# Sine and cosine of the position phases, made in the feed-forward stage and read back from memory in the position stage

## The edit

The eight operations that turn `ppT` (the phases, transposed) into `pc` and `ps` (cosine and sine, bf16) leave the unit of the position stage. They are put, as `pt_unit`, into the feed-forward stage, 8 units after the layernorm of each chunk, with two sets of buffers, and their results are stored in two tensors in memory. A unit of the position stage then loads `pc` and `ps` (bf16, 128 KB each) where it loaded `pp` (float32, 256 KB). The arithmetic is the same.

```diff
--- before.py
+++ after.py
@@ -261,6 +261,8 @@
     din("bb2", [1, 2])
     din("bo1a", [1, D])
 
+    dint("pc_sp", [NC, 128, S], BF16)
+    dint("ps_sp", [NC, 128, S], BF16)
     dint("q_sp", [NPAIR, 128, S], BF16)
     dint("k_sp", [NPAIR, 128, S], BF16)
     dint("v_sp", [NT, 128, H * 65], BF16)
@@ -740,9 +742,56 @@
     C1 = 0.044715
     C2 = 0.7978845608028654
 
+    ppb = alloc("pt_pp", [128, 2, 512], F32)
+    ptA = alloc("pt_A", [128, 2, 512], F32)
+    ptB = alloc("pt_B", [128, 2, 512], F32)
+    pcb = alloc("pt_pc", [128, 2, 512], BF16)
+    psb = alloc("pt_ps", [128, 2, 512], BF16)
+    pc_sp, ps_sp = T["pc_sp"], T["ps_sp"]
+
+    def pt_unit(u):
+        w, Dc = u // 8, u % 8
+        W = 512 * w
+        p = u % 2
+        sch.op("sync", (lambda Dc=Dc, W=W, p=p: lambda s: s.dma_start(
+            out=ppb[:, p, :],
+            in_=T["ppT"][Dc * 128:(Dc + 1) * 128, W:W + 512]))(),
+            reads=[T["ppT"]], writes=[f"ptpp{p}"], dma=True, tag="pt_l")
+        sch.op("gpsimd", (lambda p=p: lambda g: g.tensor_scalar(
+            ptA[:, p, :], ppb[:, p, :], 1.0 / TWO_PI, MAGIC,
+            ALU.mult, ALU.add))(),
+            reads=[f"ptpp{p}"], writes=[f"ptA{p}"], tag="pt_rr1")
+        sch.op("vector", (lambda p=p: lambda v: v.tensor_scalar_add(
+            ptA[:, p, :], ptA[:, p, :], -MAGIC))(),
+            reads=[f"ptA{p}"], writes=[f"ptA{p}"], tag="pt_rr3")
+        sch.op("vector", (lambda p=p: lambda v: v.scalar_tensor_tensor(
+            ptB[:, p, :], ptA[:, p, :], -TWO_PI, ppb[:, p, :],
+            ALU.mult, ALU.add))(),
+            reads=[f"ptA{p}", f"ptpp{p}"], writes=[f"ptB{p}"], tag="pt_rr4")
+        sch.op("scalar", (lambda p=p: lambda sc: sc.activation(
+            psb[:, p, :], ptB[:, p, :], AF.Sin))(),
+            reads=[f"ptB{p}"], writes=[f"ptps{p}"], tag="pt_sin")
+        sch.op("scalar", (lambda p=p: lambda sc: sc.activation(
+            ptA[:, p, :], ptB[:, p, :], AF.Sin, scale=0.5))(),
+            reads=[f"ptB{p}"], writes=[f"ptA{p}"], tag="pt_sin2")
+        sch.op("scalar", (lambda p=p: lambda sc: sc.activation(
+            ptA[:, p, :], ptA[:, p, :], AF.Square))(),
+            reads=[f"ptA{p}"], writes=[f"ptA{p}"], tag="pt_sq")
+        sch.op("gpsimd", (lambda p=p: lambda g: g.tensor_scalar(
+            pcb[:, p, :], ptA[:, p, :], -2.0, 1.0, ALU.mult, ALU.add))(),
+            reads=[f"ptA{p}"], writes=[f"ptpc{p}"], tag="pt_cos")
+        sch.op("sync", (lambda Dc=Dc, W=W, p=p: lambda s: s.dma_start(
+            out=pc_sp[Dc][:, W:W + 512], in_=pcb[:, p, :]))(),
+            reads=[f"ptpc{p}"], writes=["pcsp"], dma=True, tag="pt_st")
+        sch.op("sync", (lambda Dc=Dc, W=W, p=p: lambda s: s.dma_start(
+            out=ps_sp[Dc][:, W:W + 512], in_=psb[:, p, :]))(),
+            reads=[f"ptps{p}"], writes=["pssp"], dma=True, tag="pt_st")
+
     for c8 in range(8):
         emit_ln_chunk(st, xin_name, x_in, c8, xt, stats, lnt, psT, ln_ch,
                       nslot=4)
+        for u in range(c8 * 8, c8 * 8 + 8):
+            pt_unit(u)
         for rc in range(2):
             def p_fn(te, rc=rc):
                 for i in range(NC):
@@ -873,9 +922,9 @@
     ks = alloc("a_ks", [128, 513], BF16)
     tl = {nm: alloc("a_" + nm, [128, 512],
                     BF16 if nm in ("pc", "ps", "kvg") else F32)
-          for nm in ["pp", "A", "B", "C", "pc", "ps", "kvg",
+          for nm in ["A", "B", "C", "pc", "ps", "kvg",
                      "a1", "a2", "a3", "a4"]}
-    TK = {"pp": "tpp", "A": "tA", "B": "tB", "C": "tC", "pc": "tpc",
+    TK = {"A": "tA", "B": "tB", "C": "tC", "pc": "tpc",
           "ps": "tps", "kvg": "tkvg", "a1": "ta1", "a2": "ta2",
           "a3": "ta3", "a4": "ta4"}
     blend = alloc("a_blend", [128, NC, 512], BF16)
@@ -1109,9 +1158,11 @@
         lnk = f"lnw{wp}"
         lnv = lnv_for(wp)
         sch.op(SY, (lambda Dc=Dc, W=W: lambda s: s.dma_start(
-            out=tl["pp"][:, :],
-            in_=T["ppT"][Dc * 128:(Dc + 1) * 128, W:W + 512]))(),
-            reads=[T["ppT"]], writes=["tpp"], dma=True, tag="a_ppl")
+            out=tl["pc"][:, :], in_=T["pc_sp"][Dc][:, W:W + 512]))(),
+            reads=[T["pc_sp"]], writes=["tpc"], dma=True, tag="a_pcl")
+        sch.op(SY, (lambda Dc=Dc, W=W: lambda s: s.dma_start(
+            out=tl["ps"][:, :], in_=T["ps_sp"][Dc][:, W:W + 512]))(),
+            reads=[T["ps_sp"]], writes=["tps"], dma=True, tag="a_psl")
 
         def proj(te, wsb, boff, ps, Dc, lnv=lnv):
             for i in range(NC):
@@ -1158,30 +1209,6 @@
         sch.op(GP, lambda v: v.tensor_scalar(kc[:, 1:513], tl["A"][:, :],
                                             -2.0, 1.0, ALU.mult, ALU.add),
                reads=["tA"], writes=["kcm"], tag="a_kcos")
-        sch.op(GP, lambda v: v.tensor_scalar(tl["A"][:, :],
-                                            tl["pp"][:, :],
-                                            1.0 / TWO_PI, MAGIC,
-                                            ALU.mult, ALU.add),
-               reads=["tpp"], writes=["tA"], tag="a_rr1")
-        sch.op(V, lambda v: v.tensor_scalar_add(tl["A"][:, :],
-                                                tl["A"][:, :], -MAGIC),
-               reads=["tA"], writes=["tA"], tag="a_rr3")
-        sch.op(V, lambda v: v.scalar_tensor_tensor(
-            tl["B"][:, :], tl["A"][:, :], -TWO_PI, tl["pp"][:, :],
-            ALU.mult, ALU.add),
-            reads=["tA", "tpp"], writes=["tB"], tag="a_rr4")
-        sch.op(SC, lambda sc: sc.activation(tl["ps"][:, :], tl["B"][:, :],
-                                            AF.Sin),
-               reads=["tB"], writes=["tps"], tag="a_psin")
-        sch.op(SC, lambda sc: sc.activation(tl["A"][:, :], tl["B"][:, :],
-                                            AF.Sin, scale=0.5),
-               reads=["tB"], writes=["tA"], tag="a_psin2")
-        sch.op(SC, lambda sc: sc.activation(tl["A"][:, :], tl["A"][:, :],
-                                            AF.Square),
-               reads=["tA"], writes=["tA"], tag="a_psq")
-        sch.op(GP, lambda v: v.tensor_scalar(tl["pc"][:, :], tl["A"][:, :],
-                                            -2.0, 1.0, ALU.mult, ALU.add),
-               reads=["tA"], writes=["tpc"], tag="a_pcos")
         sch.op(V, (lambda pv=pv, pvk=pvk: lambda v: v.tensor_mul(
             tl["a1"][:, :], tl["pc"][:, :], pv[:, :]))(),
                reads=["tpc", pvk], writes=["ta1"], tag="a_m1")
```

## What the kernel has to compute

```python
x = x + attn0(layernorm(x))
# feed-forward stage of layer 0 ("l0f")
P = x_ln @ U1;  H = gelu(P @ V1 + b1);  Q = H @ U2;  x = x + Q @ V2 + b2
# position stage of layer 1 ("l1a"), x_ln = layernorm(x)
pp = pos_phases[:L]                      # an input, the same for every sequence
pos_cos, pos_sin = cos(pp), sin(pp)      # 4096 x 1024
pos_values = x_ln @ Wpv + bpv
pos_mem_cos = cumsum(pos_cos * pos_values)
pos_mem_sin = cumsum(pos_sin * pos_values)
pos_ret = (pos_cos * pos_mem_cos + pos_sin * pos_mem_sin) / sqrt(D)
key_ph = tanh(x_ln @ Wk + bk) * pi       # cos and sin of it as well
...
x = x + attn1_ffn(layernorm(x))
```

## Baseline

| | us |
|---|---|
| time before, median of 2 runs | 13,585.1 |
| the profiled execution's own time | 13,579.6 |
| its span on the slowest core | 13,578.1 |
| TensorE busy | 7,548.2 (56%) |
| ScalarE busy | 4,954.7 (36%) |
| VectorE busy | 4,395.5 (32%) |
| GpSimd busy | 819.9 (6%) |
| units of the position stage, first to last load | 4,933.9 to 8,649.3 |
| tanh of the feed-forward stage, first to last | 3,475.6 to 4,743.7 |

### Profiler output for the unedited kernel

One profiled execution on the slowest core, in us unless ns is written; L12 is line 12 of the kernel. 1 busy time (PEld: TensorE's weight loads), 2 busy tenths in 40 slices (PEclk: granted clock), 3 DMA queues, 4 the chain that ended last, 5 costly groups with the idle time before them and its releaser, 6 DMA issues.

```text
span 13578.1 us, 101440 instructions; the slowest of 8 cores (13541.1 to 13578.1 us)
## 1 busy us (share of the span) xinstructions
PE 7548.2 (56%) x24608; PEld 1999.1 (15%) x24608; DVE 4395.5 (32%) x8452; ACT 4954.7 (36%) x7694; POOL 819.9 (6%) x895
## 2 busy tenths in 40 slices
PE   5666666553445533333333333267898887798443
PEld 2211111111011111111111110022111111111111
DVE  3322222221444413333333333333343333343211
ACT  0155555440222211111111111102776666676322
POOL 0000000000000011112111212200000000000000
PEclk8777777776555566666666666687555555555666
DMA  2200000003100030000000000121000000000111
GB/s 82 71 14 14 13 14 13 23 26 114 27 25 25 25 59 8 22 23 9 19 23 20 10 21 17 35 74 60 13 1 13 13 13 13 13 1 13 45 47 48
DMA packets 237121, 380.19 MB, mean 28 GB/s; under 512 B 85493, under 2 KB 148997, under 8 KB 232198
## 3 DMA queue, kind: packets, MB, share of 16 engines
q1 hardware_dynamic: 213398, 335.88, 7.5%
q0 software_dynamic: 23152, 37.82, 1.8%
HBM read 277.08 MB, written 134.35 MB: 30 GB/s over the span
## 4 chain that ended last, share of the span: by engine, by line
PE 37%; DVE 20%; ACT 15%; DMA 11%; issue 11%; POOL 3%; DVEq 1%; SPq 1%; ACTq 0%; POOLq 0%; PEldq 0%
PE f_psS L1542 7%; PE f_psSS L1514 4%; DVE a_a L1208 3%; ACT f_e L1555 3%; PE l0a_psS L540 3%; PE l0a_psO L578 3%; ACT l0a_e L550 2%; PE a_ps L1118 2%; DVE f_acc L1524 2%; PE a_pgh L1013 2%; PE f_psO L1499 2%; PE l0a_psS L608 2%; PE f_psW L1699 1%; DVE l0f_th L777 1%; DVE l0f_sq L774 1%
## 5 line engine op out<-in xcount | busy, mean ns | idle before, releaser
L1555 ACT ACTIVATE f_e<-f_psS 128x1024 bf16<-128x1024 f32 x2048 | 2097.0, 1024 | 952.5 <-PE f_psS L1542 726.9
L1542 PE MATMUL f_psS<-f_qp,f_kp 64*128 64x512 bf16 x4096 | 1731.1, 595 | 444.7 <-DMA f_kp<-k_sp 265.2
L1524 DVE TENSOR_TENSOR f_acc<-f_acc,f_psSS 128x512 f32<-128x512 f32 x1536 | 1056.7, 688 | 1616.2 <-PE f_psSS L1514 1477.8
L550 ACT ACTIVATE l0a_e<-l0a_psS 128x1024 bf16<-128x1024 f32 (+1 forms) x1280 | 1124.1, 936 | 508.9 <-PE l0a_psS L540 499.1
L1244 PE MATMUL a_psacc<-a_blend,a_onescol 128*1 128x512 bf16 x64 | 37.5, 585 | 1767.5 <-DVE a_blend L1241 1573.4
L1514 PE MATMUL f_psSS<-f_e,f_vsc 128*64 128x512 bf16 x3072 | 803.9, 621 | 9.5 <-DVE f_acc L1524 9.5
L540 PE MATMUL l0a_psS<-l0a_qp,l0a_kp 64*128 64x512 bf16 x2304 | 673.0, 419 | 226.8 <-DMA l0a_kp<-k_sp 141.1
L578 PE MATMUL l0a_psO<-l0a_e,l0a_vp 128*65 128x512 bf16 x2304 | 683.3, 418 | 176.2 <-DVE l0a_e L562 171.3
L1542 PEld LDWEIGHTS f_psS<-f_qp,f_kp 64*128 64x128 bf16 x4096 | 264.5, 101 | 1834.9 <-issue 1833.0
L1248 ACT ACTIVATE a_A<-a_blend 128x512 f32<-128x512 bf16 x64 | 40.3, 630 | 1209.0 <-DVE a_blend L1241 1076.9
L608 PE MATMUL l0a_psS<-l0a_zrow,ones 1*64 1x512 f32 x256 | 247.5, 1068 | 408.9 <-ACT l0a_zrow L605 408.9
(11 more groups left out here) (299 smaller groups left out, 9410.4 us busy)
## 6 DMA issues: line engine op xcount, KB each, us to landing
l0a_xt<-x_in SPq DMA_DIRECT2D x64, 512.0 KB, 3.9
f_xt<-x SPq DMA_DIRECT2D x64, 512.0 KB, 4.1
x<-l0a_xn SPq DMA_DIRECT2D x32, 512.0 KB, 2.9
l0f_xt<-x SPq DMA_DIRECT2D x32, 512.0 KB, 5.6
x<-l0f_xn SPq DMA_DIRECT2D x32, 512.0 KB, 2.6
a_xr<-x SPq DMA_DIRECT2D x32, 512.0 KB, 3.9
a_pp<-ppT SPq DMA_DIRECT2D x64, 256.0 KB, 2.7
a_xg<-x SPq DMA_DIRECT2D x32, 512.0 KB, 3.8
```

The source lines that it names most:

```text
L550: lambda se: se.activation(e_sb[:, pa, hh, 512 * c0:512 * c0 + cw], psS[hh][:, 512 * c0:512 * c0 + cw], AF.Exp, scale=0.125))(),
L1524: v.tensor_add(acc[:, c - 2, :], acc[:, c - 2, :], psSS[sb][:, :]))(),
L1542: ins = te.matmul(psS[hh][:, q2 * 512:(q2 + 1) * 512], kp[64 * hh:64 + 64 * hh, b, 128 * i:128 * i + 128], qp[64 * hh:64 + 64 * hh, b, 102 ...
L1555: lambda se: se.activation(e_sb[:, pa, hh, 1024 * j:1024 * j + 1024], psS[hh][:, :], AF.Exp, scale=1.0 / 32.0, accum_out=zparts[:, pa, hh, ...
```

## Expected

The prediction took nearly everything in the changed stages as one serial chain across engines: 13,585 - 448 (position stage) + 503 (feed-forward stage) = 13,640 us, within 13,575 to 13,715, with 0.92 for within 2%.

## Timing with the edit

Run time stayed within half a per cent, up by 0.43%.

The kernel with the change took 13,671.1 us (median of 22 runs, 13,627.99 to 13,714.29); the kernel before took 13,604.25 us (median of 21 runs). The ratio is 1.0043 with a 95% interval of 1.0032 to 1.0055. The change makes the kernel slower by four tenths of a per cent; the medians lie 67 us apart.

The account below looks back on a forecast made before the run.

Parts of the forecast that it names:

- 13,585: Whole kernel: the starting time in us from which 448 was taken and to which 503 was added.
- The gain: Position stage: without the trigonometry between key cosine and scans, 7.0 us off each of 64 units, 448 us.
- The price: Feed-forward stage: the moved work, 8 units a chunk ahead of VectorE's p_fm copy, adds 62.9 us a chunk, 503 us.
- two sets of buffers would not overlap anything: Feed-forward stage: each unit's load stands in SyncE's queue behind the previous unit's stores, which wait for that unit's cosine.
- 9.29 us of a unit: Feed-forward stage: two store issues 0.65 us, landing 3.4, hand-over 0.1 and arithmetic 5.14 per unit.
- The rival in which each load lands only after 5.4 us: Feed-forward stage: loads wait out the stores ahead, adding 56 x 2.0 = 112 us, so 13,752 us.
- The loads' slack: Position stage: the bf16 loads that replace the float load have over 10 us of slack.
- The table of functions: Feed-forward stage: Sin table loads where Tanh's was, at no extra cost, as both share one load in the position stage.
- If the buffers did overlap: Feed-forward stage: a unit would cost about 3 us and the kernel's time would be near 13,330 us.

## Looking back

### Why the prediction was right

**The main cause.** The change takes 64 links out of the chain of the position stage and puts 64 others into the chain of the feed-forward stage. A unit's sine and cosine cost 6.8 us on the chain where they stood. Where they were put, a unit takes 8.73 us from one to the next, and 61.3 us a chunk of 8, because the queue of SyncE held each unit's load back behind the stores of the unit before. With sine and cosine made and stored in the feed-forward stage, but still made in the position stage as well, the kernel took 14,087 us (469 more than before). With them only left out of the position stage, and other tiles loaded in their place, it took 13,215 us (403 less); together the two nearly cancel. With nothing changed but the place of the load in SyncE's list the kernel took 13,445 us, 226 us less than the change.

**The sum, and what of it was luck.** The forecast was 448 us off and 503 on, 55 more than 13,585. By the stage stretches it was 433 off and 490 on, so both terms were too large, by 15 and 13 us, and these errors cancel. Measured were 13,671 us, 31 above the 13,640 forecast; 19 of them lie in the base, since the kernel before has a median of 13,604 over 21 runs.

**The gain, right in kind, its size read from a slow unit.** The forecast took the stretch from the key cosine to the first scan as 7.41 us, from one unit, and left 0.42 of it, so 7.0 us off each unit. On that core 59 of 64 units needed 7.07 or 7.08 us before; the one that was read had VectorE waiting 0.46 us between its two steps. After the change the median is 0.43 us. The usual unit is thus 6.64 us shorter, 426 us over 64 units with the 5 slow ones in it. Over the stage it was 6.8 us on the median core, 433 us. The cores spread: from first to last blend, the last operation of a unit, they took 3,636 to 3,649 us before and 3,208 to 3,243 after. In this stretch the granted clock of TensorE, a mean over its levels of 1.2 and 2.4 GHz, was 0.65 on cores 2 and 6 before, and 0.67 on core 2 and 0.65 on core 6 after. A gate matmul went from 432 to 427 ns on core 2 and from 435 to 446 on core 6, where the stage gained least. Why the cores differ in this, and what gave the 7 us beyond the 426, was not traced.

**The price, right in kind.** The forecast was that two sets of buffers would not overlap anything, since each engine takes its list in order. That is what the trace shows, and two kernels with the same operations in another order bear it out. Loads listed ahead of the stores took 196 us off the 7 chunks between the first and last p_fm copy (VectorE's copy of the rank projection). Loads two units ahead, with GpSimd's scaling listed ahead of the cosine, took off another 89. The Trainium skill ("Trainium Kernel Development and Optimization", Best Practices) advises to double-buffer so that DMA and compute overlap; here two buffers alone gave no overlap. The Trainium skill ("DMA: Bandwidth & Descriptors", Rules for kernel authors) says to issue the DMA early and wait for it late; the 226 us bear that out.

**A third list, named but not tried.** A chunk's units are on the chain because VectorE's list has their steps ahead of the p_fm copy: TensorE waited 494 us for 8 of these copies on core 6, where before it waited 7.5 us on core 2. The prediction put the work ahead of that copy as well. What it would give to list the units behind the copy, between the hidden blocks, no run shows.

**The terms that were mis-sized.** The prediction made 9.29 us of a unit: 5.14 of arithmetic, 0.65 for the issues, 3.4 until the load lands and 0.1 of hand-over. Measured were 4.76, 1.04 and 2.93. The 5.14 came from the same slow unit; the median before was 4.79. So one unrepresentative row made the gain about 22 us too large and the price about 17, and hid itself in the sum. The stores did not delay the load: it landed after 2.8 us on the median, where the phases alone had taken 2.7. The Trainium skill ("DMA: Bandwidth & Descriptors", Anatomy of one DMA — SWDGE (gpsimd) path) gives, for DMAs issued through GpSimd, a fit of 2.0 us plus the bytes over 436 GB/s, an estimate of 2.6 us for 256 KB; these loads are issued by SyncE, and their 2.6 at the least and 2.8 on the median agree. The errors partly cancel: 61.3 us a chunk against 62.9, 490 us against 503. The rival in which each load lands only after 5.4 us did not happen.

**A cost that was not in the sum.** After the long wait TensorE ran the second half of the rank projection with a granted clock of 0.50, its lower level, in all 8 chunks of core 2. Before, 6 of the 8 ran it at 1.00. From the first p_fm copy to the second it took 4.5 us after and 3.3 on average before, 1.3 us a chunk.

**The loads' slack.** It was said that the bf16 loads of the position stage have over 10 us to spare. That fails for the first unit of each window but the first: there they stand in SyncE's queue behind the stores of the output, and VectorE waited for them 7 times, 25.4 us in all on core 2. It cost nothing on the chain: in each of the 7 windows the copy that VectorE needs from the key cosine came only 5.4 to 5.8 us after that first product had started.

**The table of functions.** No load of a function table was to be added, and none was: in the feed-forward stage ScalarE loaded the table 8 times for Sin and no longer for Tanh. In the position stage both kernels load it 36 times at the first Sin of a unit and 21 times at its Tanh, so the reason given, that Tanh and Sin share one load there, does not hold for 36 of the 64 units. In 35 of these, after the change, a Gelu had gone before: Tanh ran under the table that was there and Sin loaded its own.

**If the buffers did overlap.** The prediction put that case near 13,330 us, from 13,585 and 3 us a unit. With loads and scaling listed early the kernel took 13,338.6 us at 3.2 us a unit. The two are nearer than the terms: against the kernel before, run beside it at 13,618, that is 280 us less where the forecast was 255.

### What to carry to other kernels

Moving work off one serial chain is worth only the difference between what it cost there and what it costs in its new place, and the new place is priced by its own lists: write down what stands ahead of each load and each first operation in the engine's queue. Here two buffers overlapped nothing while the load of the next item was listed behind the stores of this one, and no arithmetic overlapped while its first operation stood behind the last operation of this one on the same engine. List loads first, then the first step of the next item, then the last step and the stores of this one.

Before a length is taken from one unit and multiplied by 64, compare it with the unit beside it: here 0.35 us of a pause that 59 of 64 units don't have went into both terms of the sum.

### What the runs showed of the hardware that was not expected

VectorE and GpSimd can stretch each other when they run at once. In the kernel with loads and scaling listed early, VectorE's subtraction of 128x512 took 0.43 us on the median and up to 0.89 us, and GpSimd's scaling up to 1.00 us where it took 0.62. One such pair, on core 2 of that kernel:

```profile
3672.18 0.62 POOL L795 TENSOR_SCALAR pt_pc<-pt_A 128x512 bf16<-128x512 f32 x1
3672.19 0.89 DVE L774 TENSOR_SCALAR pt_A<-pt_A 128x512 f32<-128x512 f32 x1 [2.63 <-POOL pt_A L765]
```

With the loads alone listed early, where the two engines take turns, their longest were 0.43 and 0.62 us. The Trainium skill ("SBUF — State Buffer", SBUF: two separate sides) says that VectorE and GpSimd share one pair of ports, and that an operation holds it until its end where VectorE's is in a two-port mode or reads two inputs from SBUF. The one that began first kept its time here, and the delay of the other, 0.46 us, is shorter than the 0.62 that the first one took; that agrees, though no run here shows in which mode VectorE's subtraction ran. The scans of the position stage show such a difference as well, here on core 2 of the kernel with the change:

```profile
6930.39 1.15 POOL L1221 TENSOR_TENSOR a_a<-a_kc,a_kvg 128x512 f32<-128x512 bf16 x1 [0.21 <-POOL a_kc L1209]
...
6930.61 2.01 DVE L1235 TENSOR_TENSOR_SCAN a_a<-a_a,a_carsc,a_zeros 128x512 f32<-128x512 f32 x1
6931.50 2.06 POOL L1224 TENSOR_TENSOR a_a<-a_ks,a_kvg 128x512 f32<-128x512 bf16 x1
...
6935.00 1.28 DVE L1235 TENSOR_TENSOR_SCAN a_a<-a_a,a_carsc,a_zeros 128x512 f32<-128x512 f32 x1
```

A scan with GpSimd at rest took 1.28 us. The one that began during GpSimd's first product took 2.01 us, and the second product, begun during that scan, 2.06 us, where the first took 1.15. This was read from the trace and not tried by itself.
